# New orders for all engines and PSUM banks of a fused four-block graph kernel, and the first mask behind the statistics

## The chip, the cores and the metric

The kernel runs on one core of a Trainium2 chip. Times are device microseconds (us) of one launch. The engines are TensorE (PE in the rows; PEld is its weight load), VectorE (DVE), ScalarE (ACT), GpSimd (POOL) and SyncE (SP, which issues all transfers).

## The reference

16 graphs of 512 nodes with 256 features pass four blocks. Each block adds its result to `x`; its input is a normalised `x`.

```python
h = jnp.maximum(_layernorm(x, axis=-1), 0.0)
x = x + _L0_gnn_ref(adj, h, ...)   # GAT: 4 heads of 128, ELU, then one head of 256
h = jnp.maximum(_layernorm(x, axis=-1), 0.0)
x = x + _L1_gnn_ref(h, adj, ...)   # 3 layers: attention, layernorm, 1024-wide GELU MLP, layernorm
h = jnp.maximum(_layernorm(x, axis=-1), 0.0)
x = x + _L2_gnn_ref(h, adj, ...)   # one attention
h = jnp.maximum(_layernorm(x, axis=-1), 0.0)
x = x + _L3_gnn_ref(h, adj, ...)   # projections, dot-product attention, ELU
```

All attentions but the last have scores of the form `leaky_relu(a[i] + b[j])`, masked by the graph's adjacency matrix, and a softmax:

```python
si = x @ attn_w[l, :d]
sj = x @ attn_w[l, d:]
scores = si[:, :, None] + sj[:, None, :] + attn_b[l]
scores = jnp.where(scores >= 0, scores, 0.2 * scores)
scores = jnp.where(mask, scores, -jnp.inf)
attn = jax.nn.softmax(scores, axis=-1)
agg = jnp.einsum('bij,bjd->bid', attn, x)
```

## The kernel before

Everything of a graph stays on chip: its `x` (tile `X`), the masks (`MN`, `MT`), the 512 x 512 scores (`Z`), the values (`HX`, `V`, `G`). Nodes lie on the 128 partitions, in four tiles. There are three units, that is three sets of these buffers; unit 0 takes six graphs one after the other, units 1 and 2 five each, and all three run at the same time on the one core, so that one unit's products fill TensorE while another unit waits for a softmax.

The work of a graph is a list of steps (`graph_steps`): `stat` (mean and variance on VectorE, then four small steps on GpSimd), `norm` (ScalarE), `turn` (transposes on TensorE and a copy on ScalarE), and so on. A step runs on one or more engines (`RESULTS`). For each engine a word of digits in `MERGES` says whose step comes next (for TensorE a letter that says unit and PSUM bank); within a unit the steps keep the order of the list. So `MERGES` is the order of each engine, written out, and each instruction waits on semaphores for the results that it needs, and each product also for the reader of its bank's last contents. An engine works strictly in its order.

The steps that the following speaks of belong to the wide attention (one head of 256 features; 5 of them per graph, 80 in all):

- `rows` and `brow`: four transposes each on TensorE, which spread a column of scores over a PSUM bank (L873).
- `max`: VectorE, four tiles (L1093), the row maxima of the bank of `rows` plus the mask. `shift`: VectorE, two small instructions on 128 x 4 numbers, L1116 and L1118, both with two inputs in SBUF. `mrow`: TensorE spreads the shift over a bank (L873, `cols`).
- `lift`: ScalarE (L811), the leaky ReLU. `veil`: GpSimd (L729), adds the mask to a 128 x 512 tile. `sub`: VectorE (L1125), takes the bank of `mrow` off. `soft`: ScalarE's exponential (L818). `gather`: TensorE, four products of 257 columns per tile (L878).

The heads of block 0 and the last block take another path: `max` and `shift` per tile (L1110, L1131, L1133), `lift` (L807), `soft` (L823), `trans` (transposes, L873), `place` (ScalarE copies them back, L828) and `gather`. Further: `score` (VectorE, L1083), which the next `rows` waits for; `mask` (VectorE from the loaded adjacency matrix, L1046 and L1048, and GpSimd); `fold1` (VectorE, L999, folds weights once, at the start, for `cols1` on TensorE, L898); `up` and `down` (the MLP), `hT`, `haT`, `h`, `dots` (last block).

A 32-bit product is recorded as two instructions, so a product of four matmuls gives eight records; a transpose gives one.

Of the kernel before, what the change touches and what calls it, by code (L numbers as in the profile page):

```python
# [6 lines left out]
ACT = mybir.ActivationFunctionType  # L7
# [20 lines left out]
def graph_steps(first=False):  # L28
# [5 lines left out]
    def do(name, *n):  # L34
        s.append((name, n))
# [85 lines left out]
    for i in range(every):  # L121
        h, t = divmod(i, TILES)
# [78 lines left out]
def unit_steps(u):  # L201
# [33 lines left out]
    "SP": ("0000011111222220000100000011111111122222222220000000000111111111122222222220000000000111111111122222"  # L235
           "222220000000000111111111122222222220000000000111112022020200"),
    "POOL": ("0001001122112220012000000100000000021111000011000011222121111222122111022210020011210022002000222200"
           "0000001111111111111111112112200000000220000222000022202000122222112112211111111111111100000000000011"
           "1000002222211111111102220000110111222222222222111111020000222020000000022200000000222222122211111111"
           "1111101111111010200222220001000011110000000011111111111111120002002220000002220221112022000201101101"  # L240
           "0222111122221121111110000000000002222200000222222222222122211000011101011111111112022111112100222020"
           "0000202200002000000220022222211111000000010101001011111000000001111111122222222222222222111111110111"
           "1222220010001121001000011100000000111112111111122221111212122121222200022222002220000000222000002222"
           "2222222222222111000001111102111122222221222211211222222201111100001000002000202222202000202220002222"
           "2111110212121122100200011100000010001111110110000221221211111122111122020012212211000021110000022210"
           "0202020002011111111010110001000111000012111221000002222222222222222200000022211111111221111222022212"
           "1111020002220002202020000000000001111110000000000002222222020212220000002222211111111111111111111122"
           "2220000200001000000000110001111101111000011111012011000002222000002222222221112222112200200021101111"
           "1211111221112222202222000022202002020120000112111101000110101001111100000000000022222000000002222222"
           "22222202020000000000000002002202222222220002222200000000000000"),  # L250
    "ACT": ("0000101001012001002211000122000000020211000211110000022121111222111122220210011000010222200011000112"
           "1000011101000011022221110012222111111201022222211112221000001101122121100020202222011100000210022222"
           "2121020110012220002201120000121222111210002021111000000001120122221000221211120001111022212111112202"
           "2112202202010220002200022021111100020000101011121221111221111202111111110120000020000200001102000111"
           "0002222000010122220122222222112212211112011110001110111101011110001000011012000000001221000000002020"
           "0200001000111100010011110101102100010010101022002201110100000110000212221221112111211100002001122200"
           "0000010002010100100200011001001200000012000002110110222100001111110111020001000011111100001111112200"
           "1001110000111100100111112222201110101100000121111121221101222201111201202122111222011112211112021111"
           "0221111201122211022211111112212011201212122122121222222222222220201000222222010002222221000200002202"
           "2221202221111222211112222000010211222221122111022112101222220202222222012022210000110002202211222200"  # L260
           "0000020212201211112200112211220200111011121122011010202000022021000010000222000000001200102220200220"
           "2210002222000222210010000200111100221202210000000001001000011110011000022010101010001110001200010000"
           "0100001110100100001110000001101000001121001011011110000211100211101011111111002100222200001112211110"
           "0001111121011010000011111011211111212221112211111112011010001111010011111111101101000001101221200001"
           "1112220001000001112201111111122120222200200222211222211122212222120222122221222122201220111121121102"
           "2102220212100001111122220020202222222022000222222000012222222122222211222222202222202011112222222210"
           "2212222120122211112011112222022122101111112221211222222202102221222220222000022022000021000022000000"
           "0020201022220122220022202222200001002200102200010021111002212020000000011110002010021110020002212200"
           "0001222200000120111021120002122000102200010000010001011000011100011100001120210001011200001122000011"
           "2220001012111111100011102100011021222201211111101111110111200002220111222111112110111110222122221111"  # L270
           "1211011202100122111212222211112122111002211110221221211222111102202202211210000222200200212220220222"
           "2012122222211122111222020200022222212222212000222222202212110122221201222222221122122011111220111122"
           "0222201122221111001120000100010222211110222001000001200000000111101111001112100002022211001002200011"
           "1102121000000020120022221002222000220002200022221002202220200200200101000000000000002010000010200000"
           "1000001000000100001110000010100000001002011100002101110002222202212111000011211002001222211102002012"
           "1100002000111022220011100000110221000101101101101011111111111111010111111011111110111110100011111112"
           "1112110010011111112112222012011112222122220100001021221222021211100111212021112111110221112100111111"
           "1212201222112211211122202202202000100220000222222222000222020000122222020222222202222202000222222201"
           "2222221221110122222102211120111221111221210200202021002002221100002122201010000000022202022020021022"
           "2200110002220022222102022002002001202000000000000001111010101021000000020010110001101001001002000000"  # L280
           "1100000020000000200010022220100022000022100001212122222000200100010000121111220102021010000112211101"
           "0000111011110101110111101110111011210000200002200000000000200222200222202222222200020220000220000222"
           "000000002202002222002002222022220022222222020000202200000020022000000002220022200000000220002000"),
    "PE": ("abkdenghabclufghismtnopakbeadrengmdrsnutrwspunjokpfdebhvtijcebcvutcrinbcfjipgfakibfirtnktibfdqxvsoie"
           "jnoquxwimvwmhdghkadghmkrqvkdgapdbgecixtrxikoleqxjsqpgfdbuqxkwvlbexkiwvlucprqwnedbhcaofmlbpwcqvebdxgk"
           "ifeblxsqovmlpkajovudxicbvuwtqkhbnmgtspriodcbfehtaocjflmpiwsrnluxiwsbnlmpiorkndmhagbcvdehawrcflmhiojc"
           "fdehawsjflesgpqvrutsoxqnjutswpivbmdcgpinjmlcohifjkmlghafjkmlwhanbsulghafbcudgxafrcedghafjcedgpafrceo"
           "lhnamclohjfimsdhwnbdcpbcgjiefspgljiuvkpotjimnsxwtjifecqjkehcejhgdqefcbwpufqbhcnbtwcnhvhcmshhehijpmid"
           "bhdibhdgnkarpdgfcmibhlonseipjnwcaehnljokqehnlcompdncejoihlfcmaopetvcampjotepngjkplvrqnsxljimvswdpjqu"
           "ncwtxriunopsrdamnwxslrevwpijlkmwvpajtfkmpwijtnsmxoqrtvsuxwarlsuhgvqrlsexwridcehbfwqdsuxgirvtxgeijfhs"  # L290
           "wtibwsakokuvpojisufxelswxjkitxnwrsthqevwrsdxqenwjklahuvwbqmpcvtgabepsdgfibxutwnkarhulwcfaxljmokpdvij"
           "uwdkhnibewdsxvqjeglshvqbegdchvabmgdkhvqbegdchrnaegdsxrqeftswprafmdkohrfqudsxgrfdaecghbnlqsghjefghelh"
           "jgmilkhbmgaxfgblcmhfodcbmnpioklefhaokdmnaghklfabepgdfajcuodfajcpuodfqjkpmgnlirkpedaocrxnmliocfjmfikg"
# [941 lines left out]
```

## Time and profile before

| | |
|---|---|
| time, median of 3 runs | 3398.06 us (3394.93 to 3398.65) |
| the profiled execution's own time | 3398.96 us |
| its span, first to last instruction | 3397.2 us |
| TensorE busy | 3210.4 us |
| VectorE busy | 2144.1 us |
| ScalarE busy | 2107.1 us |
| GpSimd busy | 1676.7 us |
| mean granted TensorE clock | 0.982 |

Busy is the union of an engine's instructions. A granted clock of 1.0 is 2.4 GHz, 0.5 is 1.2 GHz.

### The profile page before, as it was taken

What the parts mean: (1) busy time and instruction counts of PE and PEld (TensorE: products, weight loads), DVE (VectorE), ACT (ScalarE), POOL (GpSimd) and SP (SyncE); (2) the same over time, 40 slices, a digit from 0 to 9 for tenths busy, and PEclk for the clock granted to TensorE, in tenths of its full rate; (3) what the DMA queues carried; (4) which work ended last, traced back from release to release, by engine and by line L of the source; (5) the groups of instructions that cost most, each with busy time, mean ns of one, the idle gap of its engine ahead of it and who ended that gap; (6) DMA issues with size and microseconds to landing.
All of it is one profiled execution on the core that took longest, in us unless ns stands there. A gap on an engine that the chain in (4) does not pass through costs nothing.

```text
span 3397.2 us, 46590 instructions
## 1 busy us (share of the span) xinstructions
PE 3210.4 (95%) x15136; PEld 2378.6 (70%) x15136; DVE 2144.1 (63%) x6818; ACT 2107.1 (62%) x3585; POOL 1676.7 (49%) x3832
## 2 busy tenths in 40 slices
PE   7899998989999998999999998999999999999998
PEld 5876766677676677767767766767777767676665
DVE  5586556576665668646667666556475756656555
ACT  6665444866765567646756685755757667676443
POOL 3157555244556516535555435376354554546452
PEclk9899999999999999999999999999999999999999
DMA  5000001000000000000000000000000000000000
GB/s 193 1 1 1 1 7 31 26 7 23 4 1 7 32 26 1 1 25 7 1 19 19 26 7 26 1 1 10 23 19 13 19 13 7 25 1 7 7 7 19
DMA packets 44164, 56.49 MB, mean 17 GB/s; under 512 B 4112, under 2 KB 33680, under 8 KB 43920
## 3 DMA queue, kind: packets, MB, share of 16 engines
q1 hardware_dynamic: 43920, 53.51, 4.9%
q8 instruction: 120, 1.97, 0.2%
q14 instruction: 124, 1.02, 0.1%
HBM read 45.11 MB, written 8.39 MB: 16 GB/s over the span
## 4 chain that ended last, share of the span: by engine, by line
PE 62%; DVE 15%; POOL 11%; ACT 8%; issue 4%; DMA 0%; SPq 0%; DVEq 0%; POOLq 0%; ACTq 0%
PE ring L878 53%; PE ring L873 7%; DVE V L1093 2%; POOL norm_c L703 2%; DVE Z L1083 1%; POOL Z L729 1%; ACT Z L823 1%; DVE cols L1118 1%; DVE stats L1061 1%; ACT Z L818 1%; DVE Z L1125 1%; POOL HX L752 1%; POOL norm_c L705 1%; POOL HX L750 1%; DVE Z L1110 1%
## 5 line engine op out<-in xcount | busy, mean ns | idle before, releaser
L878 PE MATMUL ring<-HX,Z 128*128 128x257 f32 x3072 | 709.0, 384 | 14.7 <-ACT Z L818 11.8
L878 PE MATMUL ring<-Z,FW 128*128 128x512 f32 x1536 | 697.5, 593 | 5.4 <-ACT Z L785 2.4
L878 PEld LDWEIGHTS ring<-HX,Z 128*128 128x128 f32 x3072 | 577.5, 192 | 121.0 <-ACT Z L818 24.4
L700 POOL TENSOR_TENSOR norm_c<-mv,c_eps 128x1 f32<-128x1 f32 x640 | 140.2, 219 | 964.7 <-DVE mv L1063 894.5
L777 ACT ACTIVATE G<-G,norm_c 128x256 f32<-128x256 f32 x384 | 229.6, 599 | 499.8 <-POOL norm_c L705 498.7
L878 PEld LDWEIGHTS ring<-Z,FW 128*128 128x128 f32 x1536 | 277.7, 190 | 273.9 <-issue 258.5
L729 POOL TENSOR_TENSOR Z<-Z,MT 128x512 f32<-128x512 f32 x256 | 292.8, 1172 | 148.6 <-ACT Z L811 148.6
L703 POOL TENSOR_TENSOR norm_c<-norm_c,c_half 128x1 f32<-128x1 f32 x640 | 365.6, 571 | 0.0
L878 PE MATMUL ring<-FW,V 128*128 128x256 f32 x1536 | 363.1, 379 | 0.0
L1153 DVE RECIPROCAL rden<-ring 128x1 f32<-128x1 f32 x640 | 103.6, 162 | 392.1 <-PE ring L878 390.7
L878 PEld LDWEIGHTS ring<-FW,V 128*128 128x128 f32 x1536 | 292.2, 190 | 39.9
L1177 DVE TENSOR_TENSOR G<-ring,HX 128x256 f32<-128x256 f32 x192 | 81.0, 422 | 360.8 <-PE ring L878 353.4
L878 PE MATMUL ring<-V,Z 128*128 128x129 f32 x2048 | 279.5, 282 | 7.6 <-ACT Z L828 4.8
L878 PEld LDWEIGHTS ring<-V,Z 128*128 128x128 f32 x2048 | 257.0, 196 | 20.8 <-ACT Z L828 9.6
L823 ACT ACTIVATE Z<-Z,cols 128x512 f32<-128x512 f32 x320 | 230.2, 720 | 52.8 <-DVE cols L1138 41.8
L811 ACT ACTIVATE Z<-ring,ab 128x512 f32<-128x512 f32 x320 | 196.6, 689 | 65.8 <-PE ring L873 65.5
L873 PE MATMUL ring<-ident,Z 128*128 128x128 f32 x1280 | 199.1, 281 | 33.6 <-ACT Z L823 31.1
L818 ACT ACTIVATE Z<-Z 128x512 f32<-128x512 f32 x320 | 189.7, 625 | 61.1 <-DVE Z L1125 60.6
L1125 DVE TENSOR_TENSOR Z<-Z,ring 128x512 f32<-128x512 f32 x320 | 202.6, 679 | 39.5 <-PE ring L873 29.5
L1110 DVE CUSTOM_DVE_ANT_0 Z<-ring,MT 128x512 f32<-128x512 f32 x256 | 173.6, 683 | 84.7 <-PE ring L878 57.7
L873 PEld LDWEIGHTS ring<-ident,Z 128*128 128x128 f32 x1280 | 154.5, 144 | 91.9 <-ACT Z L823 55.8
L807 ACT ACTIVATE Z<-Z,ab 128x512 f32<-128x512 f32 x256 | 184.8, 723 | 42.3 <-DVE cols L1110 41.9
(122 smaller groups left out, 6155.6 us busy)
## 6 DMA issues: line engine op xcount, KB each, us to landing
V<-in_adj SPq DMA_DIRECT2D x16, 1024.0 KB, 5.4
X<-in_x SPq DMA_DIRECT2D x64, 128.0 KB, 2.2
out<-G SPq DMA_DIRECT2D x64, 128.0 KB, 1.7
FW<-in_L_gnn_W SPq DMA_DIRECT2D x6, 1024.0 KB, 9.2
V<-in_L_gnn_W SPq DMA_DIRECT2D x16, 256.0 KB, 2.8
V<-in_L_gnn_attn SPq DMA_DIRECT2D x16, 256.0 KB, 3.1
W<-in_L_gnn_W SPq DMA_DIRECT2D x2, 512.0 KB, 6.7
s_row<-in_L_gnn_attn_w SPq DMA_DIRECT2D x6, 128.0 KB, 7.9
```

Of the source, the lines that this page charges most:

```text
L700: pool.tensor_tensor(c[:, 0, t:t + 1], mv[u][:, t, 1:2], c_eps[:, :], ALU.add).then_inc(s_pool, 1)
L703: pool.tensor_tensor(c[:, 1, t:t + 1], c[:, 0, t:t + 1], c_half[:, :], ALU.pow).then_inc(s_pool, 1)
L729: pool.tensor_tensor(z, z, (MN if m == HEADS else MT)[u][:, i, :], ALU.add).then_inc(s_pool, 1)
L777: act.activation(normed_place(u, k, t), measured(u, k, t), ACT.Relu if k[0] == "n" else ACT.Identity, bias=norm_c[u][:, 2, t:t + 1], scale ...
L807: act.activation(z, z, ACT.Prelu, bias=b_cols(u, m)[:, t:t + 1], scale=-1.0, alpha=SLOPE).then_inc(s_act, 1)
L811: act.activation(z, bank("brow", u, (m,), g)[:, :], ACT.Prelu, bias=a_cols(u, m)[:, t:t + 1], alpha=SLOPE).then_inc(s_act, 1)
L818: act.activation(z, z, ACT.Exp).then_inc(s_act, 1)
L823: act.activation(z, z, ACT.Exp, bias=cols[u][:, m % 2, 2, t:t + 1], scale=1.0 if m < DOTS else -1.0).then_inc(s_act, 1)
L873: ins = pe.transpose(b[:, i * P:(i + 1) * P], src, ident[:, :])
L878: ins = pe.matmul(b, left, right, start=(k == 0), stop=(k == len(lhs) - 1))
L1110: dve.tensor_tensor_reduce(z, bank(*of)[:, :], mask, -1.0, 3e38, ALU.add, ALU.min, c[:, 0, t:t + 1]).then_inc(s_dve, 1)
L1125: dve.tensor_tensor(z, z, bank("mrow", u, (m,), g)[:, :], ALU.subtract).then_inc(s_dve, 1)
```

## The change

The step list of the very first graph (unit 0) has its `mask` behind `fold1` instead of behind the second `stat`; all other graphs keep it. All five words of `MERGES` are replaced, and with TensorE's letters the bank of each product. No step is added, removed or altered, and no line of the engines' code changes (all lines below the first hunk stand one lower).

```diff
     for t in tiles:
         do("stat", "n0", t)
-        if t == 1:
+        if t == 1 and not first:
             do("mask")
         if t:
             do("norm", "n0", t - 1)
@@
     if first:
         do("fold1")
+        do("mask")
     do("cols1")
@@
 MERGES = {
-    "SP": ("0000011111222220000100000011111111122222222220000000000111111111122222222220000000000111111111122222"
...
-    "PE": ("abkdenghabclufghismtnopakbeadrengmdrsnutrwspunjokpfdebhvtijcebcvutcrinbcfjipgfakibfirtnktibfdqxvsoie"
...
```

Three places in the orders. In their rows a digit at the end of a name is the unit (`Z0`, `ab20` is `ab2` of unit 0, `V12` is `V1` of unit 2); `ring3` is a PSUM bank; `x4` counts instructions that follow each other.

TensorE, the second layer's attention of unit 0's fourth graph, from `rows` to `mrow`. Before:

```order
L873 MATMUL ring4<-ident,ab20 128x128 x4
L873 MATMUL ring1<-ident,ab20 128x128 x4
L878 MATMUL ring0<-W1,Z2 128x512 x2
L873 MATMUL ring5<-ident,cols0 128x128 x4
L873 MATMUL ring3<-ident,Z2 128x128 x4
```

And now:

```order
L874 MATMUL ring1<-ident,ab20 128x128 x4
L874 MATMUL ring6<-ident,ab20 128x128 x4
L879 MATMUL ring5<-Z1,FW1 128x512 x2
L879 MATMUL ring4<-Z1,FW1 128x512 x2
L879 MATMUL ring3<-Z1,FW1 128x512 x2
L874 MATMUL ring1<-ident,cols0 128x128 x4
L879 MATMUL ring0<-FW2,G2 128x256 x2
```

The first two rows are `rows` and `brow`, the one with `cols0` is `mrow`. One 512-wide product of unit 2 stood between them; now three of unit 1 do, and `mrow` goes into the bank that `rows` had.

VectorE, the first instructions of the program (`BN_STATS` and `BN_AGGR` are a `stat`, L1046 and L1048 a `mask`). Before:

```order
L1061 BN_STATS stats0<-X0 128x6
L1063 BN_AGGR mv0<-stats0 128x2
L1061 BN_STATS stats0<-X0 128x6
L1063 BN_AGGR mv0<-stats0 128x2
L1046 TENSOR_SCALAR MD0<-V10 128x128 x4
L1048 TENSOR_SCALAR MN0<-V10 128x2048
L1061 BN_STATS stats0<-X0 128x6
```

And now:

```order
L1062 BN_STATS stats0<-X0 128x6
L1064 BN_AGGR mv0<-stats0 128x2
L1062 BN_STATS stats1<-X1 128x6
L1064 BN_AGGR mv1<-stats1 128x2
L1062 BN_STATS stats1<-X1 128x6
L1064 BN_AGGR mv1<-stats1 128x2
L1047 TENSOR_SCALAR MD1<-V11 128x128 x4
L1049 TENSOR_SCALAR MN1<-V11 128x2048
L1062 BN_STATS stats0<-X0 128x6
```

Unit 1 now goes first, and it is its mask that stands early, behind three statistics; the mask of unit 0 stands behind `fold1`. SyncE's order follows: one tile of `X` of unit 0, unit 1's four tiles and its adjacency matrix, unit 0's other three tiles, the three weights of the heads, unit 0's matrix, then unit 2. Before it was unit 0's four tiles, the weights, unit 0's matrix, then units 1 and 2.

TensorE, the last head of unit 0's third graph: transposes (`ident,Z0`) and values products (`V10,Z0`). Before:

```order
L873 MATMUL ring3<-ident,Z0 128x128 x4
L873 MATMUL ring4<-ident,Z1 128x128 x4
L878 MATMUL ring5<-HX1,Z1 128x257 x4
L878 MATMUL ring0<-V10,Z0 128x129 x4
L873 MATMUL ring6<-ident,Z0 128x128 x4
L878 MATMUL ring7<-V10,Z0 128x129 x4
```

And now:

```order
L874 MATMUL ring5<-ident,Z0 128x128 x4
L879 MATMUL ring0<-V10,Z0 128x129 x4
L874 MATMUL ring2<-ident,Z0 128x128 x4
L879 MATMUL ring5<-V10,Z0 128x129 x4
L874 MATMUL ring3<-ident,Z0 128x128 x4
L879 MATMUL ring2<-V10,Z0 128x129 x4
```

Before, each of these products went into a bank of its own; now a transpose and, two products later, its own values product share one (`ring5`, `ring2`).

## Rows read from the trace of the kernel before

**Rows 1.** Page, part 1: busy us (share of the span), instructions.
```profile
PE 3210.4 (95%) x15136; PEld 2378.6 (70%) x15136; DVE 2144.1 (63%) x6818; ACT 2107.1 (62%) x3585; POOL 1676.7 (49%) x3832
```

**Rows 2.** Spans and mean granted clock.
```profile
core 0: 3397.2 us, clock 0.982
```

**Rows 3.** TensorE's waits, and for whom: us in total, times, longest us.
```profile
PE ring L873 <- DVE cols L1118: 40.1, 41, 4.2
PE ring L873 <- ACT HX L777: 33.6, 16, 10.5
PE ring L873 <- ACT Z L823: 31.1, 29, 3.9
PE ring L873 <- DVE ab L1083: 13.5, 14, 1.9
...
PE ring L878 <- ACT Z L828: 7.0, 9, 2.0
```

**Rows 4.** TensorE in order of time: start, duration, records.
```profile
2928.11 1.88 PE L878 MATMUL ring<-G 128*128 128x512 f32 x4
2929.84 0.60 PE L873 MATMUL ring<-ident,Z 128*128 128x128 f32 x4
2930.27 1.91 PE L878 MATMUL ring<-HX,Z 128*128 128x257 f32 x8
```

**Rows 5.** Shift and veil by line: duration ns min/median/max, first and last start.
```profile
L1116 DVE TENSOR_TENSOR cols<-cols,ab x80: 129/497/1147, 170.8 to 3339.3; 128x4 f32<-128x4 f32 x80
...
L1118 DVE SCALAR_TENSOR_TENSOR cols<-cols x80: 161/1074/1142, 171.0 to 3339.7; 128x4 f32<-128x4 f32 x80
...
L729 POOL TENSOR_TENSOR Z<-Z,MT x256: 1142/1157/1604, 199.2 to 3340.8; 128x512 f32<-128x512 f32 x128
```

**Rows 6.** TensorE, VectorE and GpSimd in order of time, 2104 to 2113 us.
```profile
2104.98 1.88 PE L878 MATMUL ring<-W,Z 128*128 128x512 f32 x4
2111.04 1.12 PE L873 MATMUL ring<-ident,cols 128*128 128x128 f32 x4 [4.18 <-DVE cols L1118]
...
2105.72 0.68 DVE L1093 CUSTOM_DVE_ANT_0 V<-ring,MN 128x512 bf16<-128x512 f32 x1
...
2108.77 1.10 DVE L1116 TENSOR_TENSOR cols<-cols,ab 128x4 f32<-128x4 f32 x1
2109.91 1.07 DVE L1118 SCALAR_TENSOR_TENSOR cols<-cols 128x4 f32<-128x4 f32 x1
...
2107.59 5.61 POOL L729 TENSOR_TENSOR Z<-Z,MT 128x512 f32<-128x512 f32 x5
```

**Rows 7.** Stretches: length, busy PE, PEld, DVE, ACT, POOL; PEclk, DMA share, GB/s.
```profile
560.00:570.00 10.00, 5.91 (x32) 4.36 (x31) 9.56 (x36) 5.23 (x10) 4.91 (x7) 1.00 0.18 54
570.00:580.20 10.20, 4.82 (x14) 3.07 (x12) 9.96 (x28) 3.62 (x7) 7.46 (x18) 0.50 0.08 26
...
733.80:737.20 3.40, 3.07 (x15) 3.07 (x16) 3.30 (x11) 1.68 (x4) 0.06 (x1) 0.51 0.00 0
2100.00:2109.40 9.40, 4.95 (x17) 2.10 (x16) 8.62 (x24) 6.88 (x13) 9.16 (x14) 1.00 0.00 1
2109.40:2119.60 10.20, 6.34 (x20) 4.96 (x21) 6.47 (x13) 7.68 (x14) 3.80 (x4) 0.50 0.00 0
...
3000.00:3300.00 300.00, 290.77 (x1276) 211.52 (x1276) 186.79 (x568) 175.53 (x292) 166.02 (x376) 1.00 0.02 6
3300.70:3304.10 3.40, 3.12 (x10) 2.67 (x11) 2.12 (x5) 1.54 (x3) 1.32 (x2) 0.50 0.02 5
```

**Rows 8.** The start: one stretch, then VectorE and TensorE in order of time.
```profile
0.00:20.00 20.00, 2.41 (x8) 1.15 (x8) 7.58 (x36) 4.61 (x8) 8.51 (x43) 1.00 0.89 289
...
13.14 0.63 DVE L1046 TENSOR_SCALAR MD<-V 128x128 bf16<-128x128 int32 x4 [8.97 <-DMA V<-in_adj]
...
16.96 0.26 DVE L999 CUSTOM_DVE_ANT_0 waste<-W,G 128x128 bf16<-128x128 f32 x1
...
22.44 1.88 PE L898 MATMUL ring<-wa,Z 128*128 128x8 f32 x8
```

More of the change, by code:

```diff
@@ L251 @@
[L251 to L283, printed above, removed]
@@ new lines @@
+    "SP": ("0111110000222220000000000111111111212222222220000000000111111111122222222220000000000111111111100000"
+           "000002222222222111111111102000000000222222222111110200202022"),
+    "POOL": ("0111000110222220012000000000010020001111000011100002121221111222221121221201100100100022220222200000"
+           "0001000110000000011000011122200001111220002202111221221111222222220000000011100001111111100010011112"
+           "1111220000022220222222222222211111111111100001011110000002000220000200002122112111222200000222220000"
+           "0000000000012222211112111111101100001111111100000000000000012111122221121211112220222020110112201111"
+           "0022022200002111110000011111111111100000122021122222122221111211211011122222200001110000011000020000"
+           "0000222222211211122122222022220000000002002122222200000000211112222111112111122020000000110000110001"
+           "0110000122220020000200000000000100000111102111111111111111222222222012222000112022211002022020000011"
+           "1200001111220002201111111100000000000022200002220000211122222222111110111100000002000101111222200000"
+           "0002222222222222221111100100000000000000020000022202222222211112212221111011111000011111010100100000"
+           "0000000011122222111112111111111111000100000000021111111000111221220211112112201212222000222221221121"
+           "1111111121111122222222222222222221111112222222202222000020022020000221221101010000001111111111111111"
+           "0010000001110000111111111220200020211112212111222222222000000111112222221111111111111110000000000000"
+           "0111111001200100001111222211111222222222022222002220000000002220000000022222222200022222002220000000"
+           "22200000000222222222000222220020220000002222200000222222222222"),
@@ new lines @@
+    "DVE": ("0111010010022212211111110000111000111011100011110002101000221112000111122211120000011011110000000222"
+           "2220000002220000222200011001102200022022221112222001100010111222222000220122220200000002202002220200"
+           "0000000111110001011100001111111222211112122111122121111222222221222111121122212000220202000000222220"
+           "2220000000000000000011111000000000000111000001011001022222000000001111122221111222111112121221222222"
+           "2222222000000000000000101000011110001010111000011111010000001011111110000000110000011002200222000000"
+           "2022222222220200022220000222200000022220000001100000000001110100000111001000001110100100111010100111"
+           "0111111100001011100001110000000000002020000111111000102222111101000110000112221211111222122222222222"
+           "2000010222211111110002222111111222211111100010000011011100002222111101112000000011111122111122212111"
+           "1222121112122222221111111112111111122211111222211110100102221222101002220111111112222220002220220000"
+           "2202220000222000000002222222222221122222111111222222222111221222111122122202012111222202001012222101"
+           "1011212202202202000000000000001010001111110000000011110000001110110001111000110111101100000000222220"
+           "0000000000220000020222211000002222020001111022220000001121000100022101001000011200110110001011112122"
+           "2110000101000011111100000000010100000000000221100000000111111111122211222112221211121122122222121111"
+           "1112222221221111100111111111111111111111111100011110011100001101200100101212002002222222222222202200"
+           "0000022221211121111122222111111111111222121121210001011100000001101110100010100000000000022222222222"
+           "2222222222202000000000000000000202220000020000222000000002222222222222222002200000222222200020022220"
+           "2011020220222000002220111211222121110100011110000111101000001100000011111100022000220202220000020000"
+           "0000000002222220002222200020112222222221000011022200022022121100000000000000000000011112200000000111"
+           "1122221111221111111100000000000000000000022200200000022222111212221122222222111111111111110001111001"
+           "0001111000022100001011100001121222202000000022221111111222221112222111221222222111111111000000000000"
+           "0100000001100001011110000111000000001111111110010000011000100111101012201011101100001001111112221111"
+           "1222222221200002222220000111220122020020022020000000011000121221200000002222000000111100000001100000"
+           "0011111111111111111112220022022010110101011012200000000000202000020200002000000002211112212222211111"
+           "1111111211112221122221111112222222222222222222222222002220002222222112220002220002202200001011111000"
+           "0111100000101111222202111222210221111111122222222222222222222222222211111111111111111111111111111221"
+           "1111111222222222211122211211222221111212221221221111111111111111122222111111222111111222111111200121"
+           "1111121112202002111111122201110020202022112102200011010100000101110100001011111111111111111111111111"
+           "1111110000000000000001010000111101100010110010011112122020111120200000222121111111222222222200000002"
+           "2200202002022200220222202200000011000002200202222000000220000002000220001112020002000211000210222220"
+           "2000001100010012111121221111222021111111122222200022222202220022200000222200222000000000222000122222"
+           "2200022201011221200001111222112010010010010111111111122221211122221111111122222222222211111112222211"
+           "1222211001122222222110001100000000000000002222200000000222222222222222200000222222220000000000000000"
+           "2222200000000222222222222222200000202222222000000000000000000020020022222220200000002222222222222202"
+           "00000222200022222222000002222222222202022002222"),
```

133 lines of the change are left out of this document (59 added, 74 removed).

## Prediction

> **What bounds the kernel now.** I read the split by engine and the granted clock first. TensorE is busy for 3210.4 of 3397.2 us [rows 1], so it stands idle for 186.8 us. Its mean granted clock is 0.982 [rows 2]; with levels of 1.0 and 0.5 that is 122 us at 1.2 GHz, which lose 61 us against 2.4 GHz. The change adds and removes no product, so these two pots, 248 us together, are all that another order can win from: the time cannot fall below about 3150 us.
>
> Next I read who TensorE waits for [rows 3]. The largest entry is `mrow` waiting for VectorE's shift (L1118): 40.1 us in 41 waits. Turns waiting for a norm (L777) follow with 33.6 us (10.5 us of it in one wait), then transposes waiting for ScalarE's exponential (L823) with 31.1 us, and `rows` waiting for the scores (L1083) with 13.5 us.
>
> Why is the shift late? [Rows 5] give its two instructions: alone they take 129 and 161 ns, but their medians are 497 and 1074 ns. GpSimd's veil (L729) takes 1157 ns. [Rows 6] show one case. TensorE has issued `rows` and `brow` and, at 2104.98, one 512-wide product. VectorE makes the four maxima from 2105.72 (and one of another unit). A run of five veils starts on GpSimd at 2107.59 and lasts 5.61 us; both parts of the shift lie inside it and take 1.10 and 1.07 us instead of 0.13 and 0.16. `mrow` starts at 2111.04, after 4.18 us of idle TensorE. So the shift is stretched while a veil runs, and the chain from `brow` to `mrow` needs 2111.04 - 2104.98 = 6.1 us here.
>
> The Trainium skill (SBUF — State Buffer, Who interferes with whom) says that a VectorE instruction with two SBUF inputs and a GpSimd instruction that reads SBUF share a read port, that the first one to start holds it to its end, and that the other is blocked. The medians near one veil's length agree. The rule speaks against hoping for too much: an order alone removes no instruction from the port, it only changes who waits, so by the rule the blocked time may come back in another chain. That is the second rival below.
>
> Last I read stretches [rows 7]. At 560 to 570 us VectorE is busy 9.56 of 10 us and TensorE 5.91; then the clock is 0.50 for 10.2 us. From 2100 to 2109.4 it is 8.62 and 4.95 of 9.4, again with 0.50 behind it. So TensorE's waits also come where VectorE has too much to do at once, and the clock falls behind them.
>
> **The change part by part.** All five orders are new, so I count in the two orders and take prices from rows. The prices: four 512-wide records take 2929.84 - 2928.11 = 1.73 us, four transposes 2930.27 - 2929.84 = 0.43 us [rows 4].
>
> *Room between `rows` and `mrow`.* For all 80 attentions of this kind I summed the TensorE work of other steps that the order puts between the two (`brow` included). Before, 27 of 80 places have less than 4 us and 41 less than 5; now 1 and 6. The median goes from 4.7 to 6.5 us. At the place of [rows 6] the room goes from 0.43 + 1.73 = 2.2 us to 0.43 + 3 x 1.73 = 5.6 us. The work that hides the shift is therefore other units' products; without it a place pays its 0.98 us (40.1 / 41). Six places below 5 us keep theirs, and a crowded place like that of [rows 6] still lacks 0.5 us, so I leave 7 of the 40.1: **-33 us**. Bounds: -20 (half stays, because VectorE has another unit's step queued in front) and -40.
>
> *The clock.* Four half-speed stretches begin at or just after such waits: 10.2, 3.4, 10.2 and 3.4 us [rows 7], 27.2 us that lose 13.6. If the waits go, most of this goes: **-10 us**, bounds 0 and -13.6.
>
> *The start.* VectorE stood 8.97 us for the first adjacency matrix, which landed at 13.14; behind it queued the rest of the statistics and then the folding, which began at 16.96, and the first `cols1` product, which needs it, starts at 22.44 [rows 8]. The new order starts with unit 1: ahead of its matrix stand five tiles of X (640 KB) instead of four tiles and three weights (1536 KB). At 289 GB/s [rows 8] 896 KB are 3.1 us. The mask of unit 0 goes behind the folding, beside unit 1's products, and costs nothing there. But the folding's weights now come behind 8 tiles and a matrix, 3072 KB with themselves against the 2560 KB that were in at 13.14, so about 1.8 us after it, at 14.9, which is 2.1 us before it began. **-2 us**, bounds 0 and -3.1. VectorE's queue order matters here: if unit 1's mask still waits long, all statistics wait behind it.
>
> *Crowding on VectorE.* I put VectorE's steps, at their median durations, into stretches of 40 us of TensorE work by the product that each follows. What exceeds 85% of a stretch sums to 168 us before and to 124 us now, a quarter less. Idle TensorE time not yet counted is 186.8 - 40.1 - 17.6 (the first 20 us [rows 8]) = 129 us; a quarter is 32. Since the next two entries of [rows 3] end on ScalarE, I take half: **-15 us**, bounds 0 and -32.
>
> *Banks.* A product waits for the reader of its bank's last contents. Reuse within 2 us of TensorE work goes from 71 to 154 places. In 8 and 47 of these the next product needs that very reader anyway (a values product in the bank of its own transpose, as in the rows of the change above), so 63 and 107 count. The nearest price is the 7.0 us in 9 waits for the copy L828 [rows 3]; scaled by 107/63 it grows by 5: **+5 us**, bounds 0 and 44 x 0.78 = +34.
>
> *The rest at nothing.* ScalarE's table loads go from 225 to 227; ScalarE is off the path in the long run, so I price them at zero. Unit 1 ends 247 us of TensorE work ahead of the end, before 189, so two units alone fill a longer stretch; from 3000 to 3300 us, mostly such a stretch, TensorE idles 9.2 of 300 us [rows 7], less than over the whole run, so this is zero too.
>
> Sum: -33 - 10 - 2 - 15 + 5 = **-55 us**. The profiled execution took 3398.96 us, 1.8 us more than its span and 0.9 us above the median of the runs shown. 3398.96 - 55 = **3344 us**.
>
> **The rivals.**
> *More is won.* The search may also cut the waits for exponentials, norms and scores. If the idle time halves (-93) and the half-speed time with it (-31), the time is near 3275 to 3300. For it: these waits hang on the same crowded VectorE. Against: the room of these chains is nearly as before in my counts (trans to gather 4.0 and 4.5 us at the median, gather to turn 5.4 and 5.5). Chance 0.13.
> *The blocked time moves.* The veils and the other engine's two-input instructions are all still there. If `rows`' waits for scores double (+13.5) and the exponentials' grow by half (+15.6) [rows 3], 29 of the 55 are given back: 3373 us, and without the clock's share 3383. Chance 0.21 (3368 to 3391).
> *It does not matter.* The new order meets new jams of the same size: within 0.2% (7 us) of 3398, about what a measurement can tell from no change. Chance 0.06.
> *Slower, by the banks.* Transposes are put into the bank of an earlier transpose after less than 2 us in 28 places, before in 4; if ScalarE is late with its copies, TensorE stands with all units behind it. At 2.0 us, the longest of these waits [rows 3], 44 places cost 88 us, and the time is about 3427. It decides from 60 / 44 = 1.4 us for each on. For it: every such wait also blocks products that are ready. Against: the mean wait is 0.78 us and only 9 were met. Chance 0.10.
>
> **How the numbers follow.** My forecast (3320 to 3368) has 0.50. The terms' bounds reach from 3398.96 - 89 = 3310 to 3413 us. I take 3305 to 3395: about 0.1 lies below (the first rival) and 0.1 above. Faster by over 0.2%: 0.50 + 0.13 + 0.21 = 0.84; same 0.06; slower 0.10.
>
> **What would show it.** Right: TensorE's waits for L1118's counterpart fall below 10 us, while the shift's medians stay near 0.5 and 1.1 us (room, not a free port). If the medians fall to 0.2 us, the port was freed instead. The clock's mean rises to 0.985 or more. The first `cols1` starts near 20 us. Wrong: waits for the copy L828 over 30 us; waits for scores or exponentials that grow by as much as the shift's shrink; a mean clock of 0.982 or less.

## The result and the profile after

The changed kernel takes **3263.81 us** (median of 4 runs, 3263.03 to 3264.48) against 3398.16 us before (3394.93 to 3398.65): ratio 0.9606, 95% interval 0.959 to 0.9623. That is 134 us less, where 55 were forecast, and 41 us below the low end of the range. It is nearest to the first rival ("more is won"), 11 us below its low end.

TensorE's row of the page after (part 1: busy us, share of the span, instructions), beside [rows 1]:

```profile
PE 3165.6 (97%) x15136; PEld 2360.9 (72%) x15136; DVE 2132.5 (65%) x6818; ACT 2100.7 (64%) x3587; POOL 1682.5 (52%) x3832
```

and its span and mean granted clock, beside [rows 2]:

```profile
core 0: 3261.8 us, clock 0.992
```

The span fell by 135.4 us. TensorE's idle time went from 186.8 to 3261.8 - 3165.6 = 96.2 us: -90.6. The mean clock of 0.992 says that 52 us ran at 1.2 GHz, before 122, so the loss fell from 61 to 26 us: -35. Some 10 us are left, which lie inside TensorE's records. (Counted from one step's start to the next one's, less its length at full speed, the waits fall by 97 us, from 229 to 132; with the clock's 35 this gives 132 of the 135.) The other engines do the same work as before: VectorE, ScalarE and GpSimd differ by less than 12 us each.

TensorE's waits of the kernel after (for whom; us in total, times, longest), beside [rows 3]:

```profile
PE ring L874 <- ACT HX L778: 21.8, 18, 5.5
PE ring L874 <- ACT Z L824: 11.2, 17, 2.1
...
PE ring L874 <- DVE ab L1084: 5.9, 11, 0.9
PE ring L874 <- ACT Z L829: 4.9, 5, 1.5
PE ring L879 <- ACT Z L829: 4.6, 5, 2.0
...
PE ring L874 <- DVE cols L1119: 4.2, 2, 3.8
```

The waits of `mrow` for the shift (L1119) fell by 35.9 us. So did the others: for exponentials (L824) by 19.9, for norms (L778) by 11.8, for scores (L1084) by 7.6. The forecast lacked most of the clock's gain and of these.

The two instructions of the shift and the veil, after, by line (ns min/median/max), beside [rows 5]:

```profile
L1117 DVE TENSOR_TENSOR cols<-cols,ab x80: 130/408/1168, 161.1 to 3204.3; 128x4 f32<-128x4 f32 x80
...
L1119 DVE SCALAR_TENSOR_TENSOR cols<-cols x80: 161/1075/1084, 161.3 to 3204.8; 128x4 f32<-128x4 f32 x80
...
L730 POOL TENSOR_TENSOR Z<-Z,MT x256: 1147/1158/1612, 190.4 to 3205.8; 128x512 f32<-128x512 f32 x128
```

The shift is nearly as slow as before: the median of its first part goes from 497 to 408 ns, that of its second stays at 1075. The same `mrow` as in [rows 6] shows what covers it now. TensorE, VectorE and GpSimd in order of time, after:

```profile
1769.19 1.04 PE L874 MATMUL ring<-ident,ab 128*128 128x128 f32 x8
...
1770.07 5.32 PE L879 MATMUL ring<-Z,FW 128*128 128x512 f32 x12
...
1771.03 4.50 POOL L730 TENSOR_TENSOR Z<-Z,MT 128x512 f32<-128x512 f32 x4 [1.05 <-ACT Z L812]
...
1772.40 0.93 DVE L1117 TENSOR_TENSOR cols<-cols,ab 128x4 f32<-128x4 f32 x1
...
1773.36 1.08 DVE L1119 SCALAR_TENSOR_TENSOR cols<-cols 128x4 f32<-128x4 f32 x1
...
1775.22 0.60 PE L874 MATMUL ring<-ident,cols 128*128 128x128 f32 x4
```

Both parts of the shift still lie inside a run of veils and take 0.93 and 1.08 us. They end at 1774.44; TensorE is busy with three 512-wide products until 1775.4 (records overlap), and `mrow` starts without a gap.

The start, after (stretch; then TensorE and VectorE in order of time), beside [rows 8]:

```profile
0.00:20.00 20.00, 5.28 (x16) 2.31 (x16) 11.53 (x58) 8.37 (x17) 11.60 (x54) 1.00 0.91 283
```
```profile
13.94 0.69 PE L874 MATMUL ring<-ident,HX 128*128 128x128 f32 x2 [5.09 <-ACT HX L778]
...
20.10 2.09 PE L899 MATMUL ring<-wa,Z 128*128 128x8 f32 x9 [0.47 <-ACT Z L786]
```
```profile
8.72 0.63 DVE L1047 TENSOR_SCALAR MD<-V 128x128 bf16<-128x128 int32 x4 [4.16 <-DMA V<-in_adj]
...
13.81 0.29 DVE L1000 CUSTOM_DVE_ANT_0 waste<-W,G 128x128 bf16<-128x128 f32 x1 [0.66 <-DMA G<-in_L_gnn_att_dst]
```

The first matrix (now that of unit 1) is in at 8.72 instead of 13.14, the folding begins at 13.81 instead of 16.96, and the first `cols1` runs at 20.10 instead of 22.44. TensorE idles 14.7 of the first 20 us, before 17.6.

Where the rest came from is seen in the middle of the run. One stretch of the kernel before, then of the kernel after (length; busy PE, PEld, DVE, ACT, POOL; clock):

```profile
500.00:1000.00 500.00, 466.51 (x2314) 349.30 (x2313) 322.79 (x1039) 328.56 (x560) 224.58 (x516) 0.99 0.05 16
```
```profile
500.00:1000.00 500.00, 491.65 (x2449) 371.02 (x2448) 344.79 (x1114) 353.08 (x602) 260.86 (x596) 1.00 0.05 15
```

TensorE idles 33.5 us there before and 8.4 after, though VectorE and ScalarE are busier.

### The profile page after: what moved, and what is told of

It reads as the page before. It is cut to its first block, busy times and chain, and to the rows that moved or that the text cites. A ratio compares the mean times of both kernels' runs of the same rounds, so it can differ in the third digit from the quotient of the medians.

```text
span 3261.8 us, 46256 instructions
## 1 busy us (share of the span) xinstructions
PE 3165.6 (97%) x15136; PEld 2360.9 (72%) x15136; DVE 2132.5 (65%) x6818; ACT 2100.7 (64%) x3587; POOL 1682.5 (52%) x3832
## 4 chain that ended last, share of the span: by engine, by line
PE 72%; ACT 9%; DVE 9%; POOL 8%; issue 2%; DMA 0%; SPq 0%; DVEq 0%; POOLq 0%; ACTq 0%
PE ring L879 62%; PE ring L874 8%; POOL norm_c L704 2%; POOL Z L730 1%; ACT Z L824 1%; DVE Z L1084 1%; ACT Z L808 1%; DVE stats L1062 1%; ACT Z L829 1%; DVE G L1165 1%; POOL norm_c L706 1%; ACT Z L819 1%; ACT L841 1%; POOL HX L753 1%; POOL HX L751 1%
## 5 line engine op out<-in xcount | busy, mean ns | idle before, releaser
L879 PE MATMUL ring<-HX,Z 128*128 128x257 f32 x3072 | 702.4, 382 | 10.5 <-ACT Z L819 8.0
L778 ACT ACTIVATE G<-G,norm_c 128x256 f32<-128x256 f32 x384 | 229.5, 599 | 459.5 <-POOL norm_c L706 458.7
L824 ACT ACTIVATE Z<-Z,cols 128x512 f32<-128x512 f32 x320 | 228.8, 716 | 58.2 <-DVE cols L1139 48.2
L829 ACT ACTIVATE Z<-ring 128x512 f32<-128x512 f32 x320 | 186.6, 587 | 33.6 <-PE ring L874 33.4
```

The source lines that it names most:

```text
L778: act.activation(normed_place(u, k, t), measured(u, k, t), ACT.Relu if k[0] == "n" else ACT.Identity, bias=norm_c[u][:, 2, t:t + 1], scale ...
L824: act.activation(z, z, ACT.Exp, bias=cols[u][:, m % 2, 2, t:t + 1], scale=1.0 if m < DOTS else -1.0).then_inc(s_act, 1)
L829: act.activation(Z[u][:, t, :], bank("trans", u, n, g)[:, :], ACT.Copy).then_inc(s_act, 1)
L879: ins = pe.matmul(b, left, right, start=(k == 0), stop=(k == len(lhs) - 1))
```

## The experiments

The two theories at the outset: *each wait counts for itself* (the room pays for the shift's waits, something else for the others), and *the waits for the shift are the seed of the others and of the low clock*. In the rows of these kernels a line is a little later where an edit added lines.

**Take the room back (after_tight).** The changed kernel with TensorE's order alone altered. In 50 places `mrow` stands as near to its `rows` as before. One place, with `mrow` the product of `cols`:

```diff
 L874 MATMUL ring<-ident,Z 128x128 x4
+L874 MATMUL ring<-ident,cols 128x128 x4
 L879 MATMUL ring<-V,Z 128x129 x8
-L874 MATMUL ring<-ident,cols 128x128 x4
```

> The changed kernel with the room taken away again: 50 of the 80 mrow are moved ahead of other units' products to about the room they had before (23 places below 4 us and 35 below 5; before it was 27 and 41, in the changed kernel 1 and 6); every other step keeps its place. Theory A: mrow's wait for the shift comes back, from 4 to 30 or 35 us, some half-speed clock with it, and the time is 3295 to 3315. Theory B: the other waits come back too, 3345 or more. Rival C: under 3280.

It took 3325.63 us (ratio to before 0.9795, 0.9779 to 0.9811), 62 us more than the changed kernel. Its waits of TensorE and its clock:

```profile
PE ring L874 <- DVE cols L1119: 54.3, 36, 3.8
PE ring L874 <- ACT HX L778: 22.6, 18, 5.8
PE ring L874 <- ACT Z L824: 9.9, 16, 2.2
```
```profile
core 0: 3321.6 us, clock 0.992
```

The waits for the shift are back in full, by 50 us. The other waits are not, and the clock stays at 0.992. So the waits for the shift are not the seed, and the clock's gain does not hang on them. The first theory is the nearer one, but the loss is larger than it expected (waits of 30 to 35 us, 3315 us at most): a place short of room costs more in the new orders (54.3 us in 36 waits) than in the old ones (40.1 in 41). Some 62 of the 134 us need the room, 72 do not.

**Give the room to the kernel before, in TensorE's order alone (before_room, before_mrow).** The first moves 42 `mrow` later, and where one comes near to its `gather`, that too. The second moves 34 and no `gather`. Edits as above, in the other direction.

> The kernel before, with one part of the change alone: in TensorE's order 42 of the 80 mrow are moved behind more products of other units (at least 5.4 us of TensorE work behind rows, where 4 places are still below 4 us; before 27 were), and the gathers behind them by as much; all other orders are as before. Theory A (each wait counts for itself, room is worth the mrow waits and the clock behind them): mrow's wait for the shift falls from 40 to under 10 us, the time to 3345 to 3360. Theory B (the mrow waits are the seed: lateness behind them makes the waits for exponentials, norms and scores and the half-speed clock): 3300 or less, with these other waits a third smaller. Rival C (TensorE's order alone is worth nothing, as the other engines' orders are made for the old one): 3390 or more, with new waits at the gathers.

> The kernel before with TensorE's order alone changed, in 34 places: mrow is moved later, so that 6 instead of 27 of 80 places have less than 4 us of TensorE work between rows and mrow, and every mrow keeps at least 2.5 us to its gather; nothing else moves. Theory 'each wait counts for itself': the 40.1 us of waits for the shift fall to 15 or less and the time to 3360 to 3375 us. Rival 'one engine's order alone is worth nothing': the time is 3390 us or more, with longer waits for exponentials, norms or gathers in place of the shorter ones for the shift.

before_room took 3545.71 us (ratio 1.0435, 1.0417 to 1.0453), before_mrow 3407.45 us (1.0031, 1.002 to 1.0042). TensorE's waits in before_room:

```profile
PE ring L873 <- ACT Z L823: 66.9, 38, 5.4
PE ring L873 <- ACT HX L777: 39.9, 17, 9.8
PE ring L873 <- ACT G L777: 36.5, 37, 3.8
...
PE ring L873 <- DVE cols L1118: 11.9, 12, 2.5
```

and in before_mrow:

```profile
PE ring L873 <- ACT Z L823: 37.6, 30, 4.0
PE ring L873 <- ACT HX L777: 33.6, 16, 10.9
PE ring L873 <- DVE cols L1118: 24.8, 17, 4.2
PE ring L878 <- ACT Z L818: 19.1, 22, 3.8
```

Both cut the waits for the shift (from 40.1 to 11.9 and 24.8 us), and both end slower, as the rival that gives one engine's order alone no worth expected. In before_mrow the 15.3 us saved come back as `gather` waiting for exponentials (L818: +7.3), transposes waiting for exponentials (L823: +6.5) and smaller ones; in before_room the transposes (L823: +35.8) and the turns waiting for norms (L777) grow most, more than the `gather` that the rival named. Since nothing but TensorE's order and with it the reuse of the banks differs, the room that it makes alone is paid for by other waits. That they come because the later `mrow` makes the softmax behind it late is the likely reading; the runs do not separate it.

**Free the port instead (before_free, after_free).** The wide shift takes one input from the PSUM bank of `rows` in place of SBUF, so that no instruction of it has two inputs in SBUF. The number read there is another one, so the edit changes the shift's value and the exponential's scale, not the amount of work.

```diff
-dve.tensor_tensor(low, most, b_cols(u, m), ALU.add).then_inc(s_dve, 1)
+some = bank("rows", u, (m,), g)[:, 0:T]
+dve.tensor_tensor(low, most, some, ALU.add).then_inc(s_dve, 1)
...
-dve.scalar_tensor_tensor(out=shift, in0=low, scalar=SLOPE, in1=low, op0=ALU.mult,
+dve.scalar_tensor_tensor(out=shift, in0=some, scalar=SLOPE, in1=low, op0=ALU.mult,
```

> The kernel before, with the shift of the wide attention off the port: both of its instructions take one input from the PSUM bank of rows instead of SBUF (the bank is held until the shift is done). This changes what the shift holds, and the exponential gets a scale of 0.0001 so that all stays finite, so the weights are other ones. If the port is why the shift is late, its two medians fall from 497 and 1074 ns to about 150 and 180, the chain from rows to mrow gets 1.2 us shorter, and mrow's wait falls from 40 to about 10 us. Theory A: 3345 to 3365. Theory B: 3310 or less. If the port is incidental: 3390 or more.

> The changed kernel with the same port-free shift. Theories A and B: room already hides the blocked shift, so nothing is left to win at mrow (4 us of waits), and the time stays within 10 us of 3264. If it falls by 20 us or more, the blocked shift still costs something elsewhere, as VectorE has about 90 us less to do.

before_free took 3364.47 us (0.9904, 0.9889 to 0.9918), some 32 us less than the kernel before, run beside it; after_free 3263.89 us (0.9611), the same as the changed kernel. The shift in before_free, by line, and TensorE's waits there:

```profile
L1119 DVE TENSOR_TENSOR cols<-cols,ring x80: 123/156/160, 169.8 to 3305.5; 128x4 f32<-128x4 f32 x80
```
```profile
L1121 DVE SCALAR_TENSOR_TENSOR cols<-ring,cols x80: 160/161/163, 170.0 to 3305.7; 128x4 f32<-128x4 f32 x80
```
```profile
PE ring L875 <- ACT HX L779: 34.2, 16, 10.4
PE ring L875 <- ACT Z L825: 31.2, 30, 3.9
PE ring L875 <- DVE ab L1085: 13.6, 14, 1.9
PE ring L875 <- DVE cols L1121: 11.7, 8, 3.6
```

The medians fall from 497 and 1074 ns [rows 5] to 156 and 161, the waits for the shift by 28 us, and the other waits stay. So the two inputs in SBUF made the shift late. (VectorE also has 73 us less to do in this run, 2071.4 against 2144.1, so not all of the 32 us need be `mrow`'s.) The Trainium skill (SBUF — State Buffer, Who interferes with whom) says that a VectorE instruction with at most one SBUF input does not contend with GpSimd outside its two-port modes; these medians agree. With the new orders the same edit is worth nothing: the room already covers the stretched shift.

**More room in the changed kernel (after_more).** Seven more `mrow` later, TensorE's order alone.

> The changed kernel with 7 more mrow moved later in TensorE's order, so that one place of 80 instead of six has less than 5 us of TensorE work between rows and mrow. The rest of the waits for the shift is 4.2 us. Theory 'each wait counts for itself': 2 to 4 us faster than the changed kernel (3260 to 3262 us). Rival 'the orders fit each other as they are': the same time or up to 10 us slower.

3268.11 us (0.9618, 0.9604 to 0.9633), some 4 us slower than the changed kernel; the waits for the shift did not fall (4.9 us), those for norms rose from 21.8 to 23.9. The rival, by which the orders fit as they are, was right.

**Is it the crowding on VectorE? (before_light, after_light)** VectorE does less, away from the shift, with unchanged orders.

```diff
-e, y = elu_exp(u, n[0]), head(u, n[0])
+e, y = elu_exp(u, n[0])[:, :, 0:16], head(u, n[0])[:, :, 0:16]
```

and likewise 32 of 256 columns in `resid` and `out`.

> The kernel before, with VectorE's work made smaller away from the chain of rows and mrow: elu on 16 of 128 columns of each head tile, the last layers' resid and out on 32 of 256 columns. It leaves out the rest of the ELU, of the residual and of the output, some 6% of VectorE's busy time. Theory 'crowding on VectorE' (TensorE's other waits come from a queue on VectorE): at least 40 us faster than before with the same orders, the granted clock at 0.987 or more. Rival 'it is the fit of the orders to each other': less than 15 us faster, the clock at 0.984 or less.

> The changed kernel with the same part of VectorE's work left out (elu on 16 of 128 columns, resid and out on 32 of 256). Theory 'crowding on VectorE': the new orders have already moved the crowding away, so at most 15 us faster than the changed kernel (3249 us or more). Rival (VectorE is as crowded as before and something else was won): as much faster as the kernel before becomes by the same edit.

before_light took 3368.38 us (0.9914, 0.9899 to 0.9929), 29 us less than before, after_light 3248.85 us (0.9563, 0.9547 to 0.9579), 15 us less than the changed kernel. The busy time of before_light:

```profile
PE 3200.6 (95%) x15136; PEld 2378.6 (71%) x15136; DVE 2036.0 (60%) x6818; ACT 2106.1 (63%) x3585; POOL 1649.0 (49%) x3832
```

VectorE has 108 us less to do in both. In the orders before, TensorE's idle time falls by 18 us only, to 168.4, and the gain of 29 us lies between the bounds of the two theories (40 and 15). In the new orders the same edit wins half as much, 15 us: the rival that expected the same gain there is refuted. That agrees with less crowding, but also with less idle time being left to win.

The traces tell more. I took for each `max` the time from the end of the last step on another engine that it needs to its own start. Over all 640 this sums to 899 us before and 895 after; for `score` it is 763 and 763, for `gather`'s part on VectorE 350 and 351. So these steps wait as long for VectorE as they did. Stretches of 10 us in which VectorE is busy for nine tenths or more did become fewer, though. Averaged over all places where such a stretch can begin:

| | such stretches | TensorE idle in them, us |
|---|---|---|
| before | 55 | 66 |
| after | 42 | 23 |
| before_light | 42 | 53 |
| before_free | 43 | 55 |

The new orders take away a quarter of the crowded stretches. But before_light and before_free take away as many with the orders before, and there TensorE still idles for 53 and 55 us while VectorE is crowded. So less crowding is worth a small part of the gain. What the new orders change is that TensorE has work while VectorE is crowded.

**Whose order carries the other half? (before_rule, after_rule, before_fifo, after_fifo)** TensorE's order is kept; those of VectorE, ScalarE and GpSimd are made anew, once by need (the step that TensorE needs soonest comes first), once as they get ready. ScalarE's first rows in before_rule, as an example:

```diff
 L785 ACTIVATE Z<-ring 128x2x128
-L777 ACTIVATE HX<-X,norm_c 128x256
-L785 ACTIVATE Z<-ring 128x2x128
 L777 ACTIVATE HX<-X,norm_c 128x256 x2
 L785 ACTIVATE Z<-ring 128x2x128 x2
+L777 ACTIVATE HX<-X,norm_c 128x256 x3
```

> TensorE's and SyncE's orders of the kernel before; VectorE's, ScalarE's and GpSimd's orders are made anew by one rule: of the steps that are ready, the one comes first whose result TensorE's order needs soonest (ready times worked out from the median durations of the trace after). Some 30% of the places hold another step than before. Theory 'the other engines' orders carry the gain': at least 60 us faster than before (3338 us or less). Theory 'TensorE's order carries it': within 30 us of before (3368 to 3428).

> TensorE's and SyncE's orders of the changed kernel, the other three engines' orders made anew by the same rule (the step that TensorE needs soonest comes first). Theory 'TensorE's order carries the gain': at least 60 us faster than TensorE's order of before with the same rule, and within 20 us of the changed kernel (3244 to 3284). Theory 'the other engines' orders carry it': less than 30 us faster than TensorE's order of before with the same rule, and 40 us or more slower than the changed kernel.

> As the run with the rule on TensorE's order of before, but VectorE, ScalarE and GpSimd serve first what is ready first, which is the order of a queue without any plan. If the order in which these engines serve matters: 30 us or more slower than before (3428 us or more). If TensorE's order has enough work between its steps to hide it: within 20 us of before.

> TensorE's order of the changed kernel, the other three engines serve first what is ready first. If the order in which these engines serve matters: 40 us or more slower than the changed kernel (3304 us or more). If TensorE's order alone hides it: within 20 us of the changed kernel. 'TensorE's order carries the gain' expects it at least 40 us faster than TensorE's order of before with the same rule.

| TensorE's order | own orders of the others | by need | first ready first |
|---|---|---|---|
| before | 3398 | 3424.13 (1.0078, 1.0063 to 1.0093) | 3729.83 (1.0981, 1.0964 to 1.0997) |
| after | 3263.81 | 3356.78 (0.9883, 0.9868 to 0.9898) | 3618.27 (1.0656, 1.0639 to 1.0674) |

Read down a column, TensorE's order alone: with the same rule for the others it is worth 67 us by need and 112 by readiness. Read along a row: by need loses 26 us on the orders before and 93 on those after, so by this rule the other orders carry the remaining 67 of 134; by readiness they carry 23 (332 and 354 us lost). Of what "TensorE's order carries it" expected, the comparisons between the orders and the one of before_rule with before held, and the one with the changed kernel (within 20 us) failed; of the other theory only that one held (40 us or more). The gain lies in both: half and half by need, five sixths in TensorE's order by readiness. The share depends on the rule, and TensorE's new order was not run with the other engines' old ones as they stand. Without a plan TensorE idles most, here before_fifo:

```profile
PE ring L878 <- ACT Z L818: 107.3, 36, 8.5
PE ring L873 <- ACT Z L823: 69.6, 48, 5.3
PE ring L873 <- DVE ab L1083: 45.8, 20, 4.4
```
```profile
core 0: 3728.2 us, clock 0.951
```

Part of this is ScalarE's own: it changes its function table 305 times instead of 225, at 1283 ns each.

**Which of the three (after_ruleV, after_ruleA, after_ruleP).** The changed kernel, one engine's order made anew by need, the others kept. As an edit, VectorE's first rows (`BN_STATS` with `BN_AGGR` is a `stat`):

```diff
 L1062 BN_STATS stats<-X 128x6
 L1064 BN_AGGR mv<-stats 128x2
-L1062 BN_STATS stats<-X 128x6
-L1064 BN_AGGR mv<-stats 128x2
-L1062 BN_STATS stats<-X 128x6
-L1064 BN_AGGR mv<-stats 128x2
-L1047 TENSOR_SCALAR MD<-V 128x128 x4
-L1049 TENSOR_SCALAR MN<-V 128x2048
 L1062 BN_STATS stats<-X 128x6
```

> The changed kernel with VectorE's order alone made anew by the rule (27% of its places hold another step). The term 'crowding on VectorE' (VectorE's order carries the second half): at least 45 of the 93 us that the rule on all three engines costs, 3309 us or more. Rival 'ScalarE's order': less than 30 us slower. Rival 'the fit of all three to each other': every one of the three runs costs 30 us or more, and their sum is more than 93.

> The changed kernel with ScalarE's order alone made anew by the rule (34% of its places hold another step). If ScalarE's order carries the second half: at least 45 us slower, 3309 us or more, with waits for exponentials and norms. If VectorE's does: less than 30 us slower. If it is the fit of all three: 30 us or more, with the sum of the three runs above 93.

> The changed kernel with GpSimd's order alone made anew by the rule (22% of its places hold another step). VectorE's or ScalarE's order carries the second half: at most 15 us slower. The fit of all three: 30 us or more slower.

VectorE alone: 3332.43 us (0.9805, 0.9789 to 0.9822), 69 more than the changed kernel. ScalarE alone: 3384.51 us (0.9956, 0.9942 to 0.9971), 121 more. GpSimd alone: 3275.54 us (0.9634, 0.9619 to 0.9648), 12 more. The waits of TensorE with VectorE's order altered:

```profile
PE ring L874 <- ACT HX L778: 41.1, 21, 13.4
PE ring L879 <- ACT Z L819: 14.7, 11, 5.6
PE ring L874 <- ACT G L778: 14.0, 16, 2.4
```

and with ScalarE's:

```profile
PE ring L879 <- ACT Z L819: 42.8, 12, 8.3
PE ring L879 <- ACT Z L829: 23.2, 15, 4.0
PE ring L874 <- ACT HX L778: 22.5, 17, 5.5
```

The three sum to 201 us, twice the 93 that the rule costs on all three at once, and ScalarE's alone costs more than all three together. So VectorE's order and ScalarE's order fit each other: with one of them made anew, the loss is most of what all three made anew cost, or more. GpSimd's matters least (so the run by "the fit of all three", which expected 30 us from GpSimd too, holds for two of them). In the first, the norms come late. The longest of these waits, 13.4 us, is at the start, and TensorE is busy for 3.3 of the first 30 us instead of 15.2: GpSimd's order is kept and has unit 1's mask early, VectorE's new order makes that mask late, and the statistics queue on GpSimd behind it. So some 12 of the 69 us are the start alone. In the second, the exponentials and copies wait in ScalarE's own queue, most behind `soft`, `lift` and `up`.

## Why the prediction was wrong

**Room between `rows` and `mrow`** (-33) was right in size and mechanism: the row fell by 35.9 us, while the shift stayed slow, and freeing the port, which the new orders do not do, is worth about as much (32 us) on the orders before and nothing on those after. The size holds for the orders before: taken back out of the new orders, the room cost 62 us (after_tight). What the term did not say is what it costs to make this room. It held other units' products to be free cover; before_mrow and before_room show that, with the other engines' orders unchanged, the cover is paid for in other waits (+10 and +148 us).

**The clock** (-10, bounds 0 and -13.6) was too small, the second miss: -35, beyond its bound. It was tied to the waits for the shift, since four half-speed stretches began behind such waits [rows 7]. after_tight refutes that tie: 54.3 us of these waits, and a clock of 0.992 all the same. A wait that stands ahead of a half-speed stretch need not be what brings it.

**The start** (-2): TensorE's idle time in the first 20 us fell by 2.9 us, and `cols1` came at 20.10. Right. What the term named as its risk occurred in small: unit 0's statistics queue behind the mask of unit 1, and a turn of unit 0 waits 5.09 us for its norm, where the longest such wait before was 10.5 us [rows 3].

**Crowding on VectorE** (-15, bounds 0 and -32) is the step that failed. The idle time that it spoke of, without `mrow`'s waits and the first 20 us, fell from 186.8 - 40.1 - 17.6 = 129 to 96.2 - 4.2 - 14.7 = 77 us: -52, beyond its bound. Its premise held, since the crowded stretches did become a quarter fewer. What failed is that it let crowding stand for all of this idle time: in before_light as many crowded stretches go, and TensorE's idle time falls by 18 us, about what the term said. The rest, which the forecast put at nothing, is that the chains fit better: in the orders after, fewer of the late steps are ones that TensorE needs at once. I took each product whose last input goes back, over the other engines, to an earlier product of its own unit (the shift's chain left out), and compared the TensorE work that the order puts between the two with the time that the chain took in the trace. The work is the shorter one in 237 of 1718 cases before and in 143 of 1821 after. Counted with the waits for a bank's reader it is 303 of 1784 and 202 of 1826, so the fall is about as large. (This says where TensorE waits, not why: the chain's time is taken from the same trace, with its queues.) The forecast had compared the room of these chains by their medians (4.0 and 4.5 us, 5.4 and 5.5) and found them alike; medians say nothing of the 237 that are short. That comparison was also the argument against the first rival, which gave "idle halves (-93), half-speed halves (-31)": measured are -90.6 and -35.

**Banks** (+5): transposes waiting for the copy in their bank went from 1.9 to 4.9 us. Over all waits that a bank's reader ended last, a count gives 16 to 19 us before, by what is taken as the end of a wait, and 17 after. The term was small, as forecast, and may be nothing.

**The rest at nothing** held: 227 table loads instead of 225, and VectorE, ScalarE and GpSimd are as busy as before. The rival that blocked time moves was refuted for the new orders (the waits for scores and exponentials fell); where one engine's order is altered alone, as in before_mrow, waits do move to other chains.

Open remains which places of ScalarE's and VectorE's orders carry their half. The fit of the two was shown as a whole, not place by place, and how much of the gain is TensorE's order and how much theirs depends on the rule that it is measured with. What brings the half-speed stretches was not tested either; the runs only show that the shift's waits alone do not.

## What to carry to other kernels

Where orders of several engines are written out, compare two of them by how many places have less room than their chain takes, not by the median room, and expect the gain of new orders to lie in the fit: one engine's order made anew alone cost 12 to 121 us, and room made in one order alone cost 10 to 148. If a small instruction is stretched beside another engine, there are two cures that do not add up: cover, or an operand elsewhere (32 us, then 0). A busy engine beside an idle one is not yet its cause: take some of its work away and see how much of the idle time goes (18 of 187 us here). And do not price the clock by the waits that stand nearest to its half-speed stretches: those waits came back by 50 us in after_tight, and the clock kept its gain.

## What was not expected of the hardware

- Mean granted clock and waits do not go one by one: 0.992 with 96.2 us of idle TensorE (after) and with 3321.6 - 3176.1 = 145.5 us (after_tight), but 0.980 with 179.5 us (after_ruleA) and 0.983 with 162.6 us (before_free).
- One operand moved from SBUF to PSUM takes a 128x4 instruction from a median of 1074 ns to 161 ns beside GpSimd's veils.
